# Causal attention with a quantised dense layer on eight cores: masks and totals over all partitions, weights in another order, transfers held back in turn, a reordered last stage, 32 more identity transposes in the opening

## The diff under test

- The mask matmul contracts over 128 partitions instead of 16, and the totals are copied and transposed over 128 partitions instead of 32.
- Weights: the second quad's w_q and w_k come ahead of the first quad's w_v and w_o; `raw` has two buffers; w_v comes with the bias as its last row, so its second half is one transfer of 128 rows instead of one of 127 and one of 1.
- Loads in the opening are no longer all issued at once: some wait until an earlier one has landed.
- The own rows' statistics go ahead of the weights on ScalarE, VectorE normalises them, and tables of ScalarE are loaded by activations of their own.
- TensorE makes two times 16 identity transposes more (`i`) in the opening.
- The last stage quantises the centred rows without waiting for the root; the root goes into the scales (`R` steps) used by the last multiply-add.
- All order strings are new.

```diff
--- before.py
+++ after.py
...
 WARM_UP = 31
+WARM_MORE = 16
 PARTS = 5
+RAWS = 2
...
-WEIGHTS = [(kind, n, half) for kinds, n in (("qk", 0), ("vo", 0), ("qk", 1), ("qk", 2), ("vo", 1), ("qk", 3), ("vo", 2), ("vo", 3))
+WEIGHTS = [(kind, n, half) for kinds, n in (("qk", 0), ("qk", 1), ("vo", 0), ("qk", 2), ("vo", 1), ("qk", 3), ("vo", 2), ("vo", 3))
...
-PE_ORDER = ("oqqxxuuuuxxSSxxSSSxxStSSSmSSSSSVSqqSSSVuuVuuVtSmSSSSVStrSSVSSSSSVVmVVVVVVVVVVSSaaSSprSVtpVpmVVVpqqVu"
-            "VuVuVuVrVSSSSSSSStVVVVVSSmVVSrSaSaSSppSppSqqSVuuVtuVmuVVSSSrVSVVSSVtSSSmVVVVVVVVVSSrSaaSSSSSSVtpVmVV"
-            "VpppVarVVVppVVVVVVVVVzwrfappzf")
-ACT_ORDER = ("GdGGhGodqhqdxxuduuhuxxhdxCCxhCxCCxCCCCEEHCHCECHCEHCEHCqqCCCuuuuCEEHHCEEHCHCsccCEEHCCCHEECCECEEHEECHE"
-             "HECHEHEHEHHHHHsccHCCaaCCCEEHHEsccHqEqHEuHEEuHHuEHuEHEHEEHCECCCCCHCCHCCEEsccHHECCHaEEHHCaCCCCqqCuuuuE"
-             "EHsccHEEHHCCECHEEHCHEEHECEHECECCCEHEEHEHEHHHHHcsHcCFCCaaCCCCCCEEHHEEsccHHEEHHaEEHEHEHEEHHEHkHDcswcza"
+PE_ORDER = ("oiqquixxuuuxxqSSSxxSqSSxxtSSmSSuuSSSSSSSSVVuuVtSmVVSSSSrVtSSVVVVVVmVSSSSSSVVVVVSSraaSSSppVtVmpVVVpqq"
+            "VuVrVuVVVVVuuVVSSSSSStSSSSmVVVSrSSSaaSppSppSqqSVuuVtuVumVVSrSSSSVVVtVVVVVVVmVSSSSSVVSSrSSSSaaSSVtVmp"
+            "VVVpppVarVVVpVpVVVVVwVVVzrfappzf")
+ACT_ORDER = ("dGGoGGqdquhdxdxuuhuxxdjqhChCCxCxqCxxCCCEEHCHCEHECHCEHCCCCuCCuuuCEEHHcEsHcCEEHCCCHEEHEECCHHEHEEHEHHEH"
+             "EECECECCCCHHHHcHscCCaaCCCEEHHEHsccEqHqEHuEEHHEEHHuEEHHEEHHuuCCCCCCCCCCEEHHEsHccCEEHCHCCaaCCCqqCuuuuE"
+             "HEsHEcCHcECHEHCCCEHEEHHEEHHEHEHEHEEHHEECHECCCCHsHccFCCCCCCaaCCEEHHEHsccEHEHEaHEEHHEEHEHHEEHkHDwsccza"
              "Dz")
-DVE_ORDER = ("nlnolynqnquluuxxluxxnMMMlMxMxMMMxMxtMMMBBMBMLMLMBLMBLLMMqqMMMMMuuuutMBBBMMBLMMLMMMLLBBccMMLMtrBBMLMB"
-             "MBMBMBBLBBLBLBLBLLLLLLLccMLMMaaMMMMprMtppBBBBBLLpccLqBqLBuLBuLLuBLuBrLBBLMBLMMMMMMMMMMtLLMMBBBBBccMM"
-             "LLrLaMLLMaMMppMMppMMqMquutuBBBuBBLBccMMMLMMLLrBLMMBLBLBMLBBBMLMtMMBBBBLBLLLLLLLcMLcMrMeeaeeaMeMeeMMe"
-             "MMeMMMtpBBBBBLLBpccppLLLLBBarBBLBLBppLZLZBLZLLZZZZZZZZZZZZZcwcrfappZZZZZZZZZZZZZZZZf")
-POOL_ORDER = ("WWWWhbWhWhWhWWWWWWWWWWWWWWWWWWWWWWWWW")
+DVE_ORDER = ("nlonqlnnqulyuuxxnuxxlMlMMMMqMMxMxqxMtMxMBBMBMLLBMLMBLMLMMMMMMMMuuuutMBBBBBLBcMMBMcMMMMrBBLtLMLMLLBLB"
+             "BLLBLLBLBLBMBMBMMMMLLLLcLMcMMraaMMMMMpptBBpBLLBLpccBqLqLuBBBBBLLBBLLBruLLLLuuMMMMMMMMMtMMMMBBBBBLLMc"
+             "cMrLMLLMaaMMppMMppMMqMquutuBuBBLBMLBcMMcLMMLMMMLBrBBBLBtLLBLLBLBLLBBBBBMLLMLMMMLLMccMrMeMeeeMMeeMMee"
+             "aeMMMatBBpBLLBLpccppBLBBLBaLrBBBLLpLpLZBZBZLZLZZZLZRZwRRRRccrfappZZZRZRZRZRZRZZf")
+POOL_ORDER = ("WWWWhWWbhWWhWWhWWWWWWWWWWWWWWWWWWWWWW")
...
-        raw = sb("raw", [P, COLS])
+        raw = sb("raw", [P, RAWS, COLS])
...
-        keys_masked = sb("keys_masked", [STEP, P], F32R)
+        keys_masked = sb("keys_masked", [P, P], F32R)
...
-        ident_step = sb("ident_step", [STEP, STEP], F32R)
+        ident_step = sb("ident_step", [P, STEP], F32R)
...
-                if w is w_v and half == DC - 1:
-                    sp.dma_start(dst[P - 1:P, :], b_v[:, n * COLS:(n + 1) * COLS]).then_inc(raw_loaded, 16)
-                    return sp.dma_start(dst[0:P - 1, :], w[P:SUM_ROW, n * COLS:(n + 1) * COLS])
                 if w in (w_q, w_v):
                     return sp.dma_start(dst, w[half * P:(half + 1) * P, n * COLS:(n + 1) * COLS])
                 rows = slice(n * COLS + half * 2 * P, n * COLS + (half + 1) * 2 * P)
                 return sp.dma_start(dst.rearrange("p (h n) -> p h n", h=2), w[rows, :].rearrange("(h p) n -> p h n", p=P))
 
+            def load_first(k):
+
+                kind, n, half = WEIGHTS[k]
+                load_half(first_raw[:, k * COLS:(k + 1) * COLS], w_q if kind == "q" else w_k_t, n, half).then_inc(first_loaded[k], 16)
+
+
             sp.dma_start(y[:, :, :], x_own.rearrange("(n p) d -> p n d", p=P)).then_inc(own_loaded, 16)
+            load_first(0)
+            load_first(1)
+            sp.wait_ge(own_loaded, 16)
             sp.dma_start(column[:, :], columns).then_inc(column_loaded, 16)
-            for half in range(2):
-                load_half(first_raw[:, half * COLS:(half + 1) * COLS], w_q, 0, half).then_inc(first_loaded[half], 16)
+            load_first(2)
+            load_first(3)
+            sp.wait_ge(first_loaded[0], 16)
             load_rows(0)
-            for half in range(2, 4):
-                load_half(first_raw[:, half * COLS:(half + 1) * COLS], w_k_t, 0, half - 2).then_inc(first_loaded[half], 16)
+            sp.wait_ge(first_loaded[2], 16)
             load_rows(1)
-            sp.dma_start(base[0:STEP, 0:P], key_no.broadcast_to([STEP, P])).then_inc(constants_loaded, 16)
+            sp.dma_start(base[:, 0:P], key_no.broadcast_to([P, P])).then_inc(constants_loaded, 16)
+            sp.wait_ge(x_loaded[0], 16)
             load_rows(2)
             load_rows(3)
             sp.dma_start(bo_rows[:, :], b_o.rearrange("(a n) -> a n", a=1).broadcast_to([P, DM])).then_inc(bo_loaded, 16)
             for k, (kind, n, half) in enumerate(WEIGHTS[FIRST_WEIGHTS:]):
 
-                if k > 0:
-                    sp.wait_ge(weight_split, FIRST_WEIGHTS + k)
+                if k >= RAWS:
+                    sp.wait_ge(weight_split, FIRST_WEIGHTS + k - RAWS + 1)
                 if kind == "v" and half == 0:
                     if n == 0:
                         sp.wait_ge(mask_done, 1)
-                    sp.dma_start(base[:, :], w_v[SUM_ROW:DM, n * COLS:(n + 1) * COLS].broadcast_to([P, COLS])).then_inc(base_loaded, 16)
-                load_half(raw[:, :], {"q": w_q, "k": w_k_t, "v": w_v, "o": w_o}[kind], n, half).then_inc(raw_loaded, 16)
+                    else:
+                        sp.wait_ge(base_taken, 2 * n)
+                    sp.dma_start(base[:, :], w_v_last[:, n * COLS:(n + 1) * COLS].broadcast_to([P, COLS])).then_inc(base_loaded, 16)
+                load_half(raw[:, k % RAWS, :], {"q": w_q, "k": w_k_t, "v": w_v, "o": w_o}[kind], n, half).then_inc(raw_loaded[k % RAWS], 16)
...
-                    eye = ident_step[:, :].unsqueeze(1).broadcast_to([STEP, cols, STEP])
+                    eye = ident_step[:, :].unsqueeze(1).broadcast_to([P, cols, STEP])
...
-                last = slice(P - P // QUAD, P)
                 for e in range(QUAD):
-                    mm = pe.transpose(bank[:, e * P // QUAD:(e + 1) * P // QUAD], sum_row[last, e * P:(e + 1) * P], ident[last, last])
+                    mm = pe.transpose(bank[:, e * P:(e + 1) * P], sum_row[:, e * P:(e + 1) * P], ident[:, :])
...
+            def warm(_):
+
+                for _ in range(WARM_MORE):
+                    pe.transpose(score[:, 0, 0:P], ident[:, :], ident[:, :])
...
-                act.activation(sum_row[last, :], product[last, DC - 1, :], ACT.Copy).then_inc(sum_copied, 1)
+                act.activation(sum_row[:, :], product[:, DC - 1, :], ACT.Copy).then_inc(sum_copied, 1)
...
+            act.wait_ge(eps_done, 1)
+            act.activation(unused[:, :], eps_col[:, :], ACT.Sqrt)
             for kind, *at in ACT_STEPS:
...
-                if k == 0:
-                    dve.wait_ge(column_loaded, 16)
-                    dve.tensor_scalar(bq_col[:, :], column[:, 0:HEADS], SCALE, None, ALU.mult).then_inc(bias_scaled, 1)
                 dve.wait_ge(std_done, k + 1)
                 _, moments, std, rstd, shift = norm_scratch(k)
                 n = std.shape[1]
+                if k == 0:
+                    link(dve.reciprocal(rstd, std))
+                    link(dve.tensor_tensor(shift, rstd, rstd, ALU.mult))
+                    link(dve.scalar_tensor_tensor(shift, moments[:, :, 1], LN_EPS, shift, ALU.add, ALU.mult))
+                    link(dve.tensor_scalar(shift, shift, -0.5, 1.5, ALU.mult, ALU.add))
+                    link(dve.tensor_tensor(rstd, rstd, shift, ALU.mult))
+                    for i in range(HALVES):
+                        ins = dve.tensor_scalar(own_rows[:, i, :], y[:, i, :], moments[:, i, 0:1], rstd[:, i:i + 1], ALU.subtract, ALU.mult)
+                    ins.then_inc(h_done, 1)
+                    return
...
-                if k < NORM_STEPS:
-                    ins = end_norm_step(r, k)
-                else:
-                    rows, magic = (t[:, r, :].rearrange("p (b d) -> p b d", d=P) for t in (yq_rows, yq_magic))
-                    ins = fp8_step(k - NORM_STEPS, rows, magic, *(scales[:, 1, i, r * DC:(r + 1) * DC] for i in range(3)))
-                ins.then_inc(row_step[r], 1)
-
-            def end_norm_step(r, k):
-                stats, moments, *columns = last_norms
-                std, rstd, newton, var_eps = (t[:, r:r + 1] for t in columns)
+                stats, moments, *_ = last_norms
+                rows, magic = yq_rows[:, r, :], yq_magic[:, r, :]
+                blocks = rows.rearrange("p (b d) -> p b d", d=P)
+                largest_, inv = (scales[:, 1, i, r * DC:(r + 1) * DC] for i in (0, 2))
                 if k == 0:
```

(115 more changed lines are left out.)

15 lines of the change are left out of this document (6 added, 9 removed).

## What the kernel has to compute

```python
def _L0_attn_ref(query, w_q, b_q, w_k, b_k, w_v, b_v, w_o, b_o):
    B_, T_, _ = query.shape          # 1, 2048; 256 features, 16 heads of 128
    q = (query @ w_q + b_q).reshape(B_, T_, NUM_HEADS, HEAD_SIZE)
    k = (query @ w_k + b_k).reshape(B_, T_, NUM_HEADS, HEAD_SIZE)
    v = (query @ w_v + b_v).reshape(B_, T_, NUM_HEADS, HEAD_SIZE)
    logits = jnp.einsum('bthd,bThd->bhtT', q, k) * jax.lax.rsqrt(jnp.float32(HEAD_SIZE))
    mask = (i >= j).astype(logits.dtype)
    logits = logits - 10000000000.0 * (1.0 - mask)
    weights = jax.nn.softmax(logits, axis=-1)
    attn = jnp.einsum('bhtT,bThd->bthd', weights, v).reshape(B_, T_, NUM_HEADS * HEAD_SIZE)
    return attn @ w_o + b_o

def _quant_dequant(x_flat):          # blocks of 128 in fp8 e4m3
    xb = x_flat.reshape(-1, BLOCK)
    s = jnp.max(jnp.abs(xb), axis=1, keepdims=True) / MAXVAL      # MAXVAL = 448
    q = (xb / s).astype(jnp.float8_e4m3fn)
    return (q.astype(jnp.float32) * s).reshape(x_flat.shape)

x = x + _L0_attn_ref(_layernorm(x), ...)                          # eps = 1e-5
x = x + _quant_dequant(_layernorm(x)) @ _quant_dequant(weight).T
```

## The kernel as it stood

| what | value |
|---|---|
| times | 350.86, 354.45, 365.86 us; median 354.45 us |
| profiled execution | 352.26 us, span of the slowest core 350.7 us |
| busy: TensorE, VectorE, ScalarE, GpSimd | 308.4, 231.3, 173.7, 87.8 us |
| TensorE busy from 90 to 140 us, and from 190 to 240 us | 50.00 of 50 us in each |
| granted clock, 0 to 8 us, 8 to 16, 16 to 24, 24 to 32, 32 to 40 | 1.00, 0.75, 0.61, 0.82, 0.76 |
| first 31 identity transposes (L689) | from 1.94 us, 5.15 us busy |
| own rows transposed (L510), first query projection, first scores | from 13.92, 16.64 and 32.37 us |
| transfer of 127 rows of w_v on the chain of waits | 12.04 us, from 31.28 us |
| last stage on VectorE, from its first statistics (L1047) to the last rounding step (L1015) | 338.46 to 344.66 us |

### Profiler output for the unedited kernel

The page is one execution under the profiler, slowest core; times in us unless marked ns, Lnnn a source line. Parts: engine busy times, 40 slices in busy tenths (PEclk is TensorE's granted clock), DMA queues, the critical chain, the costliest instruction groups (busy, mean ns, idle before and its releaser), DMA issues.

```text
span 350.7 us, 6321 instructions; the slowest of 8 cores (343.7 to 350.7 us)
## 1 busy us (share of the span) xinstructions
PE 308.4 (88%) x1779; PEld 272.6 (78%) x1779; DVE 231.3 (66%) x502; ACT 173.7 (50%) x325; POOL 87.8 (25%) x86
## 2 busy tenths in 40 slices
PE   5287999289999999989999999999999997999732
PEld 5175986189888899888888889988888887888731
DVE  1478578223699945589934687488866969885253
ACT  0667549113477845167822572477665328363200
POOL 0538097334330001233424030340000304400000
PEclk9676999769999999999999999999999999899555
DMA  6820011120220000002021200112001001100000
GB/s 127 278 62 10 23 33 54 36 60 32 62 63 28 2 1 3 16 16 60 32 62 39 53 0 25 30 40 61 3 0 31 4 27 35 30 3 1 15 0 15
DMA packets 10474, 12.87 MB, mean 37 GB/s; under 512 B 824, under 2 KB 7880, under 8 KB 10440
## 3 DMA queue, kind: packets, MB, share of 16 engines
q1 hardware_dynamic: 10168, 12.21, 12.1%
q10 hardware_dynamic: 272, 0.26, 0.3%
HBM read 12.21 MB, written 0.26 MB: 36 GB/s over the span
## 4 chain that ended last, share of the span: by engine, by line
PE 74%; DMA 7%; POOL 6%; issue 4%; DVE 4%; ACT 2%; SPq 0%; DVEq 0%; POOLq 0%; ACTq 0%
PE product L495 29%; PE score L495 24%; PE shared L495 14%; DMA raw<-w_v 3%; PE score L575 2%; DMA raw<-w_q 2%; DMA logits<-w_q 2%; POOL h_lo L475 1%; DVE y L994 1%; PE max_rows L594 1%; PE shared L583 1%; POOL h_hi L473 1%; POOL wo_lo L438 1%; ACT logits L709 1%; POOL wv_lo L438 1%
## 5 line engine op out<-in xcount | busy, mean ns | idle before, releaser
L781 ACT ACTIVATE logits<-score 128x512 f32<-128x512 f32 (+1 forms) x72 | 40.9, 573 | 65.5 <-DVE largest L950 54.2
L495 PE MATMUL score<-u_hi,ht_hi 128*128 128x512 f32 (+3 forms) x192 | 68.8, 358 | 1.1 <-ACT logits L781 0.7
L495 PE MATMUL product<-p_hi,h_hi 128*128 128x512 f32 (+3 forms) x192 | 66.8, 348 | 0.4 <-DVE c_lo L852 0.4
L495 PE MATMUL score<-u_lo,ht_hi 128*128 128x512 f32 (+3 forms) x192 | 65.8, 343 | 0.0
L495 PE MATMUL score<-u_hi,ht_lo 128*128 128x512 f32 (+3 forms) x192 | 65.6, 343 | 0.0
L495 PE MATMUL product<-p_lo,h_hi 128*128 128x512 f32 (+3 forms) x192 | 65.6, 342 | 0.0
L495 PE MATMUL product<-p_hi,h_lo 128*128 128x512 f32 (+3 forms) x192 | 65.6, 343 | 0.0
L969 DVE TENSOR_TENSOR p_lo<-logits,p_hi 128x512 fp32r<-128x512 f32 (+1 forms) x72 | 53.4, 753 | 14.1 <-ACT p_hi L792 14.0
L950 DVE TENSOR_TENSOR largest<-score,largest 128x512 f32<-128x512 f32 (+7 forms) x88 | 45.7, 519 | 24.5 <-PE score L575 11.6
L792 ACT ACTIVATE p_hi<-logits 128x512 fp32r<-128x512 f32 (+1 forms) x72 | 42.6, 602 | 16.0 <-PE product L495 15.3
L785 ACT ACTIVATE logits<-logits 128x512 f32<-128x512 f32 (+1 forms) x72 | 42.0, 602 | 14.5 <-DVE logits L964 14.1
(11 more groups left out here) (125 smaller groups left out, 492.1 us busy)
## 6 DMA issues: line engine op xcount, KB each, us to landing
logits<-x SPq DMA_DIRECT2D x4, 512.0 KB, 8.3
raw<-w_o SPq DMA_DIRECT2D x8, 256.0 KB
raw<-w_q SPq DMA_DIRECT2D x6, 256.0 KB
raw<-w_k_t SPq DMA_DIRECT2D x6, 256.0 KB
base<-w_v SPq DMA_DIRECT2D x4, 256.0 KB, 3.6
raw<-w_v SPq DMA_DIRECT2D x4, 256.0 KB
raw<-w_v SPq DMA_DIRECT2D x4, 254.0 KB
logits<-w_q SPq DMA_DIRECT2D x2, 256.0 KB, 6.7
```

Source lines behind the costliest of these rows:

```text
L495: mm = pe.matmul(dst, lhs[a], rhs[b], start=start and i == 0, stop=stop and i == 2)
L781: act.activation(logit_cols(v, f), score_bank(v, f)[:, 0:fill_width(v, f)], ACT.Copy).then_inc(copied, 1)
```

## On the chip

Faster: a run takes 9.8% less time than it did.

The changed kernel takes 318.32 us (median of 317.16 to 320.05), where the kernel before takes 353.23 us (median of 350.86 to 354.45). The ratio of the means is 0.9025, 95% interval 0.8947 to 0.9104: about 34.5 us less. The span of the slowest core went from 350.7 to 318.4 us. TensorE's busy time fell from 308.4 to 293.3 us although it does 32 matmuls more, and its idle time from 42.3 to 25.1 us. (In some executions of any kernel one half of the chip runs at a lower clock, as in one of the kernel before, 365.86 us, with which its median is 353.84 us; all other times and ratios here leave those out.)

The account below looks back on a forecast made before the run. TensorE was taken to bound the kernel, through its idle time at the two ends and its own steps' cost. From 352.5 us, minus 11 (weights), 4 (opening), 10 (masks) and 1.5 (last stage) gave 326 us, range 318 to 338.

Parts of the forecast that it names:

- The gap for the weights: Second quad's query projection waits 7.9 us for GpSimd's w_q split; wait goes, some 3 us of half clock return: minus 11.
- The masks: Mask matmuls changing from 128 to 16 partitions and back: 40 times 0.3 us should go, minus 12, or minus 10.
- the discount from 12 to 10 for overlap: Mask matmuls: of the 12 us saving only 10 was counted, as some overlaps.
- The opening: Own rows ready near 8 us instead of 13.9, query projection near 11 to 12 instead of 16.64: minus 4.
- The 32 transposes: Extra transposes on TensorE in the opening: fill gaps, but may cost 1 to 2 us.
- The last stage: End of the kernel: loses about 1.5 us of dependent VectorE steps, while the root steps fill its waits.
- the sum: Whole kernel: 352.5 - 11 - 4 - 10 - 1.5 = 326 us.
- The totals' transposes: Transposes of the totals on TensorE: should cost about what they did, with no term in the sum.

## Review

### Why the prediction was right, and what it priced too low

Forecast were 326 us, with a range of 318 to 338; measured were 318.32, just inside. The direction and the main cause were right; the saving was forecast as 26.5 us and is about 34.5. Below, a kernel's marks (the first scores, the end of a unit of 128 rows, the last statistics) are medians over the eight cores of one profiled execution.

**Main cause.** TensorE bounds the kernel, and two repairs on its own path give over 60% of the gain. The weights' part of the change alone took the kernel from about 352 us to 340.8 (ratio 0.9664, 11.8 us). Masks over 128 partitions on top of that gave 330.8, another 10.0 us; taken back alone in the changed kernel they cost 12.1 us.

**The gap for the weights: forecast 11 us, measured 11.8.** The forecast added the 7.9 us wait of the second quad's query projection and 3 us for the matmuls behind it, which ran at 1.2 GHz. With the weights' part alone the projection follows at once, with starts 0.12 us apart instead of 0.21, and the second unit ends 9.6 us earlier. Not in the forecast were 2.5 us after the sixth unit, where in the kernel before TensorE's clock falls a second time on five cores. The late load stood behind a transfer of 127 rows that took 12.04 us for 254 KB; as 128 rows and 256 KB such loads of w_v land in 3.8 us (median). While that transfer runs in the kernel before and no other does, the busy share of the sixteen transfer engines, second to last here, is 0.06, one sixteenth:

```profile
32.00:43.00 11.00, 10.65 (x56) 9.04 (x55) 7.43 (x26) 7.10 (x15) 2.37 (x1) 0.82 0.06 24
```

The Trainium skill's page "DMA: Bandwidth & Descriptors", section "Why a DMA increments its semaphore by 16 and not by 1", says that 127 partitions leave a transfer on a single engine and 128 spread it over sixteen; the share and the two durations agree. No run here changed that transfer alone, so how the 11.8 us divide between it, the order and the second buffer is open.

**The masks: forecast 10 us, measured 10.0 to 12.1.** The count from the timeline, 0.3 us at each of 40 masks, was right. With only the partition count put back in the changed kernel, the distance over a mask went from 0.55 to 0.86 us, and the last unit ended 11.2 us later, 0.28 for each mask. So the discount from 12 to 10 for overlap was too large there: the kernel before showed TensorE busy for 50.00 of 50 us in the middle, with nothing to hide the cost. The Trainium skill's page "TensorEngine Tiling (Array Packing)", section "Key Properties", says that changing the tiling mode drains TensorE. The pause on either side of the 16-partition matmul would fit that; no run here shows that such a matmul is a change of mode, or that this is the mechanism.

**The opening: forecast 4 us, seen 1 to 3.** The own rows' transposes start at 7.69 to 10.15 us over the eight cores (forecast near 8), and started at 12.02 to 16.07 before, since their root no longer waits for w_q. The first query projection starts at 11.7 us instead of 17.0, as forecast, though what it waits for (0.82 us on one core) is VectorE's low part of the own rows and not GpSimd's split. But the first scores start only 1.7 us earlier than before (31.06 and 32.77), and 1.0 us earlier than with weights and masks changed alone (32.07). At the end of the second unit the lead over that kernel is 3.0 us, with the new order of the first quads in it. The forecast took part of the projection's lead for a lead of the kernel; what holds the first scores back was not tested. The 32 transposes, forecast to cost 1 to 2 us, and the loads held back are side shows: against the kernel before, the changed kernel has the ratio 0.9025, without the transposes 0.902, and with no load held back 0.9027. The first transposes fill a wait of about 2.5 us and cost nearly nothing on six cores; on two, whose clock had fallen, the projection starts at 13.65 and 13.94 us, where without them no core starts it later than 12.38.

**The last stage: forecast 1.5 us, measured 1.7** from first statistics to last rounding step (6.15 to 4.45 us).

**The step that failed** is the sum: it put nothing down for the totals, for the new orders, and for TensorE's clock near the end. The totals' transposes "should cost about what they did"; with the totals alone back on 32 partitions each of the eight groups takes 0.09 us more, and the last unit ends 0.7 us later. Against the kernel with only weights and masks changed, the changed one leads by 3.0 us at the end of the second unit, 4.5 at the sixth, 6.5 at the eighth and last, and 10.2 at the last statistics. The 3.7 us between these two last marks come in the main with the clock: the stretch takes 15.1 to 15.3 us on all cores of the kernel with only weights and masks changed, at a granted clock of 0.56 to 0.66, and in the changed kernel 11.1 to 11.9 us at 0.86 to 0.90 on six cores, but 14.1 to 14.2 at 0.64 on two, the slowest among them. At the low clock in both, about 1 us of it remains. The changed kernel with the masks or the totals alone put back has it short on two cores of eight, and without the added transposes on all eight. So this part falls out by core and execution, and as far as the forecast goes it is luck; what decides it was not tested. The orders' share is argued from the marks and was not run alone.

### What to carry to other kernels

Where TensorE is busy without a break, measure a small matmul by the distance of the starts around it, not by its own duration: a mask matmul of 16 partitions showed 0.29 us and one padded with zeros to the 128 partitions of its neighbours 0.19, but the starts around them were 0.86 and 0.55 us apart. Before speeding up an engine that makes another wait, look at what its input stands behind, here a transfer of 127 rows and a single buffer: order, buffers and that transfer, changed together, removed a 7.9 us wait without any work being saved. Idle matmuls that hold TensorE's clock (here a median of 1.00 instead of 0.77 of full speed from 16 to 24 us) can still leave the time almost unchanged, 0.6 us at the last unit here. When two variants differ by about 3 us, read the same marks on every core before naming a cause: with the totals put back on 32 partitions 0.7 us of some 3 belonged to the totals, and most of the rest to a clock that differed from core to core behind them.

### What the runs showed of the hardware that was not expected

**VectorE stood still for GpSimd.** In one profiled execution of the changed kernel the own rows are ready at 7.9 us on some cores and at 10 on others. VectorE and GpSimd on core 0:

```profile
6.60 0.17 DVE L902 TENSOR_SCALAR logits<-logits 128x2 f32<-128x2 f32 x1
6.87 0.16 DVE L903 TENSOR_TENSOR logits<-logits 128x2 f32<-128x2 f32 x1
7.14 0.73 DVE L905 TENSOR_SCALAR logits<-y,logits 128x256 f32<-128x256 f32 x2
```

```profile
7.93 2.51 POOL L461 TENSOR_TENSOR wq_lo<-logits,wq_hi 128x512 fp32r<-128x512 f32 x2 [6.02 <-ACT wq_hi L731]
```

and on core 1, where w_q landed earlier:

```profile
6.75 1.05 DVE L902 TENSOR_SCALAR logits<-logits 128x2 f32<-128x2 f32 x1
7.90 1.10 DVE L903 TENSOR_TENSOR logits<-logits 128x2 f32<-128x2 f32 x1
9.12 0.73 DVE L905 TENSOR_SCALAR logits<-y,logits 128x256 f32<-128x256 f32 x2
```

```profile
6.50 2.49 POOL L461 TENSOR_TENSOR wq_lo<-logits,wq_hi 128x512 fp32r<-128x512 f32 x2 [4.59 <-ACT wq_hi L731]
```

The same operations on two elements per partition take 0.16 and 0.17 us ahead of GpSimd's subtractions and 1.05 and 1.10 us under them, each ending about when one of the two subtractions does. On the slowest core, 7, the pair at L905 took 2.70 us instead of 0.73. An early weight thus goes with own rows that are ready 2 us later. The Trainium skill's page "SBUF — State Buffer", section "SBUF: two separate sides", calls the port pair that the two engines share an exclusive lock: GpSimd, or a VectorE operation in a two-port mode or with two inputs from SBUF, whichever starts first, holds it for its whole instruction. The trace agrees, with 1.05 for 0.17 us. No run here moved GpSimd's work away to measure what that is worth.

**The late own rows could also cost the clock.** Core 7 and then core 0, the 16 added transposes:

```profile
11.03 3.16 PE L695 MATMUL score<-ident 128*128 128x128 f32 x16
8.48 1.91 PE L695 MATMUL score<-ident 128*128 128x128 f32 x16
```

On core 7, the slowest, TensorE had been idle for 2.30 us ahead of the own rows, and the granted clock was 0.50 from 11 to 13 us, so the transposes took 3.16 us and the first query projection started at 13.94 us. On core 0, at full clock, they took 1.91 us and it started at 11.21. Core 1 had waited 2.80 us and kept its full clock, so the wait alone does not decide.
